# A mixture-of-experts stage on one core: low halves written over the raw weights, gathered rows in two buffer pairs, down product two chunks behind

### What is the reference?

```python
# T = 1024 tokens, D = 512, E = 16 experts, I = 2048, C = 128 tokens per expert
topk_weight, topk_idx = jax.lax.top_k(scores, C)
xg = flat_x[topk_idx]
g = jnp.einsum('ecd,eid->eci', xg, Wg)
u = jnp.einsum('ecd,eid->eci', xg, Wu)
h = jax.nn.gelu(g, approximate=False) * u
eo = jnp.einsum('eci,edi->ecd', h, Wd)
eo = eo * topk_weight[..., None]
flat_out = jnp.zeros_like(flat_x).at[topk_idx.reshape(-1)].add(eo.reshape(-1, d))
```

### What does the change do?

- The low halves are written over the raw weights, at the same address, and not into a buffer of their own. The reload of Wg and Wu then waits until TensorE has used the slot (`g_ps`, `u_ps`) instead of until VectorE has split it; Wd is reloaded after its down product.
- The halves of the gathered rows have two buffer pairs, for odd and even experts. TensorE turns the rows of expert e+1 in chunk 2 of expert e (chunks count from 0), where it was chunk 3, and ScalarE and VectorE split them there.
- The down product lags two chunks. In a chunk TensorE does the gate pass, the down product of chunk n-2, the transposes of `h` of chunk n-1, and then the pass for `u`. The product `h` is computed one chunk later on VectorE, ahead of its splits.
- Weighing the result of expert e-1 moves on VectorE from chunk 0 of expert e to chunk 2. GpSimd's program is unchanged.

```diff
-    slots = sb("c_slots", [P, NI, 3, 4, 512], F32)
+    slots = [sb(f"c_slots{n}", [P, 3, 4, 512], F32) for n in range(NI)]
...
+    in_place = Map(nc, free)
+    slots_lo = [in_place(f"c_slots_lo{n}", [P, 3, 4, 512], F32R) for n in range(NI)]
     weh = nc.alloc_sbuf_tensor_at("c_weh", [P, 2, 2, 4, 512], F32R, offset=free - 2 * KD * T * 4)
-    wel = nc.alloc_sbuf_tensor_at("c_wel", [P, 2, 2, 4, 512], F32R, offset=free + NI * 3 * 4 * 512 * 4)
+    after_hs = Map(nc, free + NI * 3 * 4 * 512 * 4)
+    xgth, xgtl = after_hs("c_xgth", [P, 2, KD, C], F32R), after_hs("c_xgtl", [P, 2, KD, C], F32R)
+    assert after_hs.offset <= free + NI * 3 * 4 * 512 * 4 + KI * T * 4
     ex = Map(nc, x_at)
-    gelu_e, h, ht = ex("c_gelu_e", [C, 2, D], F32), ex("c_h", [C, 2, D], F32), ex("c_ht", [P, 2, 4, C], F32)
-    xgth, xgtl = ex("c_xgth", [P, KD, C], F32R), ex("c_xgtl", [P, KD, C], F32R)
+    gelu_e, h = ex("c_gelu_e", [C, 2, D], F32), ex("c_h", [C, 2, D], F32)
+    ht = ex("c_ht", [P, 2, 4, C], F32)
     assert ex.offset <= x_at + G * D * 4
...
-                def reload(e, n):
-
-                    for a in range(2):
-                        sp.wait_ge(we_lo, after_split(e, n, a))
-                        load_slot(e, n, a)
-
-                def after_split(e, n, a):
-                    v = 2 * ((e - 1) * NI + n) + a + 1
-                    return v if isinstance(v, int) else sp.snap(v)
-
-                def reload_down(e, n):
-                    if not isinstance(e, int) or e:
-                        v = (e - 1) * NI + n + 1
-                        sp.wait_ge(d_used, v if isinstance(v, int) else sp.snap(v))
-                    load_slot(e, n, 2)
-
-                def expert_slots(e):
-                    reload(e, 0)
-                    reload_down(e - 1, 2)
-                    reload(e, 1)
-                    reload_down(e - 1, 3)
-                    reload(e, 2)
-                    reload_down(e, 0)
-                    reload(e, 3)
-                    reload_down(e, 1)
-
-                expert_slots(1)
-                with sp.Fori(2, E) as e:
-                    expert_slots(e)
-                reload_down(E - 1, 2)
-                reload_down(E - 1, 3)
+                def reload(e, n, a):
+
+                    used = (g_ps, u_ps, d_used)[a]
+                    v = (e - 1) * NI + n + 1
+                    sp.wait_ge(used, v if isinstance(v, int) else sp.snap(v))
+                    load_slot(e, n, a)
+
+                def behind(e, first, last):
+
+                    for n in range(NI):
+                        if not last:
+                            reload(e + 1, n, 0)
+                        if n < 2 and not first:
+                            reload(e, n + 2, 2)
+                        elif n >= 2 and not last:
+                            reload(e + 1, n - 2, 2)
+                        if not last:
+                            reload(e + 1, n, 1)
+
+                behind(0, True, False)
+                with sp.Fori(1, E - 1) as e:
+                    behind(e, False, False)
+                behind(E - 1, False, True)
...
-                def times_rows(e, n, a):
-
-                    pe.wait_ge(we_lo, 2 * (e * NI + n) + a + 1)
+                def times_rows(e, par, n, a):
+
+                    pe.wait_ge(we_lo[a], e * NI + n + 1)
                     for k in range(KD):
-                        mm = products(pe, ps[:, n % 2 * 2 + a, :], (xgth[:, k, :], xgtl[:, k, :]), (weh[:, a, n % 2, k, :], wel[:, a, n % 2, k, :]), k == 0, k == KD - 1)
+                        mm = products(pe, ps[:, n % 2 * 2 + a, :], (xgth[:, par, k, :], xgtl[:, par, k, :]),
+                                      (weh[:, n % 2, a, k, :], slots_lo[n][:, a, k, :]), k == 0, k == KD - 1)
...
-                def expert(e, first, last):
+                def expert(e, par, first, last):
 
                     pe.wait_ge(xgt_ready, e + 1)
                     for n in range(NI):
-                        before = (e, n - 1) if n else (e - 1, NI - 1)
-                        times_rows(e, n, 0)
-                        if n or not first:
-                            turn(*before)
-                        times_rows(e, n, 1)
-                        if n == NI - 1 and not last:
+                        times_rows(e, par, n, 0)
+                        if n >= 2:
+                            down(e, n - 2)
+                        elif not first:
+                            down(e - 1, n + 2)
+                        if n:
+                            turn(e, n - 1)
+                        elif not first:
+                            turn(e - 1, NI - 1)
+                        if n == 2 and not last:
                             turn_rows(e + 1)
-                        if n or not first:
-                            down(*before)
+                        times_rows(e, par, n, 1)
 
                 turn_rows(0)
-                expert(0, True, False)
-                with pe.Fori(1, E - 1) as e:
-                    expert(e, False, False)
-                expert(E - 1, False, True)
+                expert(0, 0, True, False)
+                with pe.Fori(0, E // 2 - 1) as ee:
+                    expert(ee * 2 + 1, 1, False, False)
+                    expert(ee * 2 + 2, 0, False, False)
+                expert(E - 1, 1, False, True)
+                down(E - 1, 2)
                 turn(E - 1, NI - 1)
                 down(E - 1, NI - 1)
...
-                def turned_rows(e):
+                def turned_rows(e, par):
                     act.wait_ge(xgt_ps, e + 1)
-                    act.wait_ge(u_ps, e * NI)
-                    act.activation(xgth[:, :, :], ps[:, 6, :].rearrange("p (k n) -> p k n", k=KD), ACT.Copy).then_inc(xgt_hi, 1)
-
-                def split_expert(e, n):
-                    for a, used in ((0, g_ps), (1, u_ps)):
-                        act.wait_ge(slot_in[n][a], (e + 1) * 16)
-                        if not (isinstance(e, int) and e == 0 and n < 2):
-                            act.wait_ge(used, e * NI + n - 1)
-                        act.activation(weh[:, a, n % 2], slots[:, n, a], ACT.Copy).then_inc(we_hi, 1)
-
-                def expert(e, last):
+                    if not isinstance(e, int) or e >= 2:
+                        act.wait_ge(u_ps, (e - 1) * NI)
+                    act.activation(xgth[:, par], ps[:, 6, :].rearrange("p (k n) -> p k n", k=KD), ACT.Copy).then_inc(xgt_hi, 1)
+
+                def split_weights(e, n, a):
+                    act.wait_ge(slot_in[n][a], (e + 1) * 16)
+                    if not (isinstance(e, int) and e == 0 and n < 2):
+                        act.wait_ge((g_ps, u_ps)[a], e * NI + n - 1)
+                    act.activation(weh[:, n % 2, a], slots[n][:, a], ACT.Copy).then_inc(we_hi[a], 1)
+
+                def expert(e, par, first, last):
                     for n in range(NI):
-                        if n < NI - 1:
-                            split_expert(e, n + 1)
-                        elif not last:
-                            split_expert(e + 1, 0)
+                        if not (last and n == NI - 1):
+                            for a in range(2):
+                                split_weights(*((e, n + 1) if n < NI - 1 else (e + 1, 0)), a)
                         gelu_expert(e, n)
-                    if not last:
-                        turned_rows(e + 1)
+                        if n == 2 and not last:
+                            turned_rows(e + 1, 1 - par)
 
                 act.wait_ge(su_ps, 2 * KI)
-                split_expert(0, 0)
+                for a in range(2):
+                    split_weights(0, 0, a)
                 act.wait_ge(y_ready, G)
-                turned_rows(0)
-                expert(0, False)
-                with act.Fori(1, E - 1) as e:
-                    expert(e, False)
-                expert(E - 1, True)
-
+                turned_rows(0, 0)
+                expert(0, 0, True, False)
+                with act.Fori(0, E // 2 - 1) as ee:
+                    expert(ee * 2 + 1, 1, False, False)
+                    expert(ee * 2 + 2, 0, False, False)
+                expert(E - 1, 1, False, True)
...
-                def split_expert(e, n):
-                    for a in range(2):
-                        dve.wait_ge(we_hi, 2 * (e * NI + n) + a + 1)
-                        dve.tensor_tensor(wel[:, a, n % 2], slots[:, n, a], weh[:, a, n % 2].bitcast(F32), ALU.subtract).then_inc(we_lo, 1)
-
-                def turned_rows(e):
+                def split_weights(e, n, a):
+                    dve.wait_ge(we_hi[a], e * NI + n + 1)
+                    dve.tensor_tensor(slots_lo[n][:, a], slots[n][:, a], weh[:, n % 2, a].bitcast(F32), ALU.subtract).then_inc(we_lo[a], 1)
+
+                def turned_rows(e, par):
                     dve.wait_ge(xgt_hi, e + 1)
```

(117 more changed lines are left out.)

### What did one profiled run look like?

The page is one execution under the profiler, slowest core; times in us unless marked ns, Lnnn a source line. Parts: engine busy times, 40 slices in busy tenths (PEclk is TensorE's granted clock), DMA queues, the critical chain, the costliest instruction groups (busy, mean ns, idle before and its releaser), DMA issues.

```text
span 1593.4 us, 22211 instructions
## 1 busy us (share of the span) xinstructions
PE 1415.3 (89%) x7946; PEld 1113.4 (70%) x7946; DVE 926.7 (58%) x1352; ACT 621.1 (39%) x826; POOL 272.2 (17%) x206
## 2 busy tenths in 40 slices
PE   4888898888699999776878878999999999999997
PEld 4788898887588888654557656666666666666664
DVE  4667766767425656422488325666666666666663
ACT  3545544544224434311212114444444444444441
POOL 0333223333012121100212001111111111111111
PEclk9999999999789999887789898999999999999999
DMA  6222212221110111001611008999999999999971
GB/s 239 61 81 61 80 60 60 76 64 41 34 40 27 53 34 45 27 0 34 251 46 39 20 33 343 391 336 344 340 339 340 347 346 332 347 332 338 345 260 30
DMA packets 79336, 263.48 MB, mean 165 GB/s; under 512 B 6696, under 2 KB 42792, under 8 KB 54568
## 3 DMA queue, kind: packets, MB, share of 16 engines
q1 hardware_dynamic: 75720, 254.65, 44.0%
q0 software_dynamic: 3584, 8.39, 2.2%
HBM read 254.63 MB, written 8.39 MB: 165 GB/s over the span
## 4 chain that ended last, share of the span: by engine, by line
PE 48%; DVE 2%; issue 1%; DMA 0%; ACT 0%; DVEq 0%; POOLq 0%; SPq 0%; ACTq 0%; POOL 0%
PE ps L1241 14%; PE ps L43 11%; PE ps L44 10%; PE ps L45 10%; PE ps L1232 2%; DVE c_hsl L1443 1%; PE ps L1217 0%; DVE c_best_at L1412 0%; DVE c_hs L1403 0%; DMA c_s_raw<-in_su 0%; PE ps L1169 0%; DVE c_wel L1465 0%; DVE c_best_at L1415 0%; DVE c_xn L1367 0%; ACT all_xth L1293 0%
## 5 line engine op out<-in xcount | busy, mean ns | idle before, releaser
L1465 DVE TENSOR_TENSOR c_wel<-c_slots,c_weh 128x2048 fp32r<-128x2048 f32 x128 | 287.0, 2284 | 0.0
L1331 ACT ACTIVATE c_weh<-c_slots 128x2048 fp32r<-128x2048 f32 x128 | 242.6, 1909 | 40.8 <-PE ps L45 40.8
L43 PE MATMUL ps<-c_weh,c_xgtl 128*128 128x512 f32 x512 | 229.7, 449 | 4.3 <-DVE c_xgtl L1469 4.3
L1241 PE MATMUL ps<-c_slots,c_ht 128*128 128x512 f32 x512 | 230.3, 593 | 0.8 <-DVE c_ht L1460 0.8
L44 PE MATMUL ps<-c_wel,c_xgth 128*128 128x512 f32 x512 | 203.6, 398 | 0.0
L45 PE MATMUL ps<-c_weh,c_xgth 128*128 128x512 f32 x512 | 203.5, 397 | 0.0
L1460 DVE COPY c_ht<-ps 128x512 f32<-128x512 f32 x64 | 44.3, 692 | 207.8 <-PE ps L1232 207.8
L1241 PEld LDWEIGHTS ps<-c_slots,c_ht 128*128 128x128 f32 x512 | 96.1, 190 | 96.9 <-issue 91.7
L1319 ACT ACTIVATE c_gelu_e<-ps 128x512 f32<-128x512 f32 x64 | 38.3, 599 | 243.8 <-PE ps L45 243.8
L43 PEld LDWEIGHTS ps<-c_weh,c_xgtl 128*128 128x128 f32 x512 | 97.2, 190 | 42.8 <-issue 19.9
L44 PEld LDWEIGHTS ps<-c_wel,c_xgth 128*128 128x128 f32 x512 | 97.3, 190 | 28.7 <-issue 11.2
(11 more groups left out here) (250 smaller groups left out, 3389.5 us busy)
## 6 DMA issues: line engine op xcount, KB each, us to landing
c_slots<-in_wg SPq DMA_DIRECT2D x64, 1024.0 KB, 6.9
c_slots<-in_wu SPq DMA_DIRECT2D x64, 1024.0 KB, 7.5
c_slots<-in_wd SPq DMA_DIRECT2D x64, 1024.0 KB, 8.6
ctxT_raw<-in_ctxT SPq DMA_DIRECT2D x32, 385.5 KB, 3.8
ctx_raw<-in_ctx SPq DMA_DIRECT2D x32, 384.0 KB
b_wqk_raw<-in_attn_wq SPq DMA_DIRECT2D x10, 256.0 KB, 3.0
b_wqk_raw<-in_attn_wk SPq DMA_DIRECT2D x10, 256.0 KB, 3.4
b_wv_raw<-in_attn_wv SPq DMA_DIRECT2D x9, 256.0 KB, 4.1
```

The lines of the kernel that those rows point to most:

```text
L43: pe.matmul(out, wl, xh, start=start, stop=False)
L1241: mm = pe.matmul(ps[:, 5, :], ht[:, n % 2, k, :], slots[:, n, 2, k, :], start=(n == 0 and k == 0), stop=(n == NI - 1 and k == 3))
L1331: act.activation(weh[:, a, n % 2], slots[:, n, a], ACT.Copy).then_inc(we_hi, 1)
L1465: dve.tensor_tensor(wel[:, a, n % 2], slots[:, n, a], weh[:, a, n % 2].bitcast(F32), ALU.subtract).then_inc(we_lo, 1)
```

### How fast was the old version?

| | |
|---|---|
| time, median of 3 | 1601.45 us (1596.26 to 1603.18) |
| span of the profiled execution, first to last instruction | 1593.4 us (its own time is one like those above; the span leaves out what lies before the first and after the last instruction) |
| busy share of the span | PE 89%, PEld 70%, DVE 58%, ACT 39%, POOL 17% |
| mean granted TensorE clock | 0.947 |
| from 1240 to 1340 us, of 100 us | PE 100.00, DVE 63.68, ACT 46.03, POOL 16.07; granted clock 1.00; DMA share 0.92 at 341 GB/s |
| from 940 to 990 us, of 50 us | PE 40.43; granted clock 0.86; DMA share 0.58 |
| `h` product, DVE | 0.68 us each |
| hidden copy `c_ht`, DVE | 0.69 us each |
| a 128x512 matmul of the gate pass at full clock, as the profile models it | 0.39 to 0.40 us, starts 0.23 us apart |

### What was predicted before the run?

TensorE was taken to bound the experts, busy for all 100 us at full clock. 14 stalls x 7.4 = 104 us, less up to 5 us won elsewhere, gave about +98 us: 1698 us, range 1655 to 1728 us.

### Faster or slower?

Run time went up by 7.7%.

The changed kernel takes 1720.64 us (median of 4, 1717.82 to 1721.63); the kernel before took 1598.86 us beside it (1595.30 to 1603.18). The ratio is 1.0772, with a 95% interval of 1.0741 to 1.0804: 122 us slower. The profiled execution took 1721.63 us, with a span of 1719.5 us and a mean granted clock of 0.913 (0.947 before).

The account below looks back on a forecast made before the run.

Parts of the forecast that it names:

- The cause: The gather, issued behind scatter and weighing, reaches TensorE's row transposes late in chunk 2, for experts 2 to 15, 14 times.
- wait for the rows: TensorE, at its row transposes in chunk 2, waits about 5.4 us for the gather, 14 times.
- matmuls at the lower clock behind a wait: After each stall, about eleven matmuls take 0.63 us where 0.40 is usual, costing some 2 us more, 14 times.
- won elsewhere: Later slot frees and a further lagging down product win back up to 5 us of TensorE's gap at the start.
- TensorE's arrival: TensorE reaches the row transposes after gate pass, four transposes (3.2 us) and down product (about 3.5 us), at 6.7 us.
- the issue of the gather: On GpSimd, the gather is issued 3.84 us after the weighing starts, at 4.6 us from the chunk's start.
- The other estimate: The gather lands 7.5 us after its issue, at 12.1 us, where the median before was 8.8 us.

### Why was the prediction right, and which terms were off?

**The cause.** The change moved TensorE's transposes of the next expert's gathered rows into the same chunk (a quarter of an expert) as the weighing on VectorE that the gather stands behind in GpSimd's order (weigh, scatter, gather). TensorE waited for rows 14 times, 95.8 us in all, and had none of these waits before. This was forecast, with the number 14. Putting the gather ahead of the scatter, and nothing else, brought the changed kernel from 1720.6 to 1586.8 us. Moving the transposes in the kernel before from its chunk 3 to chunk 1, at whose start the weighing runs there, and nothing else, brought it to 1731.3 us (one run) with 14 waits, 96.8 us in all. So the late reload of the slots, the low halves in place and the lag of the down product had no part in the loss.

**The sum.** The prediction was +98 us; the medians differ by 122 us. Its three terms, against the traces:

| term | predicted | measured |
|---|---|---|
| wait for the rows | 14 x 5.4 = 76 us | 95.8 us, 14 x 6.84 |
| matmuls at the lower clock behind a wait | 14 x 2 = 28 us | 34.7 us, 14 x 2.5 (the rest of the loss) |
| won elsewhere | up to 5 us | 9.8 us |
| experts in all | +98 us | +120.7 us (95.8 + 34.7 - 9.8) |

That the total came out near is in part luck: one step failed and another error made up for over half of it.

**The wait** was mis-sized, at 5.4 us where it was 6.84. Two of its steps came out: the weighing was put 0.8 us and TensorE's arrival 6.7 us after the chunk's start, and they were 0.86 and 6.75 us (1306.71 and 1312.60, from 1305.85). The step that failed is the issue of the gather: the prediction took from the kernel before that it comes 3.84 us after the weighing starts. It was 7.26 us, because the weighing now stands right ahead of VectorE's two subtractions of 2.28 us each. GpSimd's product of one column took 2.10 us where it took 0.19, and ended at 1309.70 us, just as the first subtraction did (1307.37 + 2.28 = 1309.65); its scatter issue took 3.48 where it took 1.60. With the weighing put behind the subtractions (1694.9 us, one run), the two took 0.19 and 1.61 us again, and the gather was issued after 3.84 us. The Trainium skill (SBUF — State Buffer, "SBUF: two separate sides") says that VectorE and GpSimd share a port pair as an exclusive lock, which a VectorE operation with two SBUF inputs holds for its whole length against a GpSimd operation that reads SBUF. The trace agrees for the product: both inputs of the subtraction and that of the product lie in SBUF, and 2.10 us is the rest of one subtraction.

The other estimate, 7.5 us from issue to landing, was too long: it was 5.4 us at the median. Part of the old 8.8 us was the same delay at another place: there the gather's own issue, at 1324.75 us, took 2.98 us beside the subtractions, where it now takes 1.03. The subtractions of the kernel before:

```profile
1324.55 4.48 DVE L1465 TENSOR_TENSOR c_wel<-c_slots,c_weh 128x2048 fp32r<-128x2048 f32 x2
```

That is 1.95 of the 3.4 us between 8.8 and 5.4; for the other 1.4 us no run here isolates a cause. From the weighing to the landing it was about 3.84 + 8.8 = 12.6 us before and 7.26 + 5.4 = 12.7 us after. Taking the old chain as a whole would have given a wait of 0.86 + 12.6 - 6.75 = 6.7 us. That it fits so well is partly chance: with the rows turned one chunk later the same chain took up to 7.26 + 11.4 = 18.7 us.

**The clock.** The prediction took from the gap at the stage's start that matmuls run slower behind a wait, and put this at 2 us. That came out, at a little more: in the 5.6 us after a wait the granted clock was 0.60, matmuls took 0.63 us where 0.39 to 0.40 is usual, and the four transposes of the rows, which the prediction left out, took 1.12 us where 0.60 is. In all it is 2.5 us a wait and a quarter of the loss.

**The gain elsewhere**, up to 5 us, was to come out of the few microseconds that TensorE waits for its first rows, and there the prediction was wrong in place and size. The 4.3 us wait at the stage's start stayed. Instead an expert without waits became 0.62 us shorter: 37.79 us against 38.41, and the kernel with the gather put ahead was at 0.9926 of the time before (0.9900 to 0.9952). TensorE's matmuls start 0.2333 us apart throughout the old passes and about 0.2275 apart in the new ones after the first few, which is about 9 us over 64 chunks of 24 matmuls. Turning `h` after the pass for `u`, so that the 24 matmuls in one run are parted again, gave back 0.19 of the 0.62 us (37.98 us; the time rose to 0.9960 of before). What makes the other 0.43 us stays open.

### What carries over to other kernels?

When a consumer is moved earlier, follow its data back through every queue that is served in order: here a gather stood behind a scatter that needs an unrelated result, and one order of two issues was worth 134 us. When such a chain is measured from a trace, ask for each link which other engine's work stretches it and whether the change puts that work beside another link: here the stretch moved from the gather's issue to the product and the scatter's issue ahead of it. On a kernel in which TensorE is never idle, a wait costs more than its length: here 6.8 us of waiting cost 9.3 us on average (an expert took 46.1 to 47.7 us from one weighing to the next, where 37.79 is usual).

### What did the runs show of the hardware?

- GpSimd's operations and its indirect DMA issues are stretched while VectorE subtracts from SBUF to SBUF. A one-column product took 2.10 us instead of 0.19, a scatter issue 3.48 instead of 1.60, a gather issue 2.98 instead of 1.03. With the weighing behind the subtractions, clear of them, from weighing to landing took 3.84 + 4.1 = 7.9 us instead of 12.7; 3.4 us of the difference is the earlier issue, and the DMA share beside the gather was also lower there (0.71).
- The median time from issue to landing of the same 128-row gather went from 4.1 to 8.8 us between kernels, and single ones took up to 11.4 us. In the changed kernel, where TensorE waits for 14 of the 16 gathers, they took 5.3 to 5.7 us once the experts ran, at a DMA share of 0.82 beside one; with the rows turned one chunk later they took 5.5 to 11.4 us, at 0.93 to 0.98. So a margin read in the kernel that waits was too large for the other: asking for the rows 9.3 us later, against waits of 6.8 us, promised 2.5 us to spare and still left 6 waits. That the thinner loads are the reason is not shown.
- Matmuls of the same shape at a granted clock of 1.00 start 0.2333 or 0.2275 us apart, steadily, depending on the kernel around them.
- After 6.8 us of idle time TensorE's granted clock was 0.50 (1.2 GHz) for the first 2.6 us, and a wait left 2.5 us of slow work behind it.
